# A first chunk of six tiles, with x turned by the vector engine and its row means taken out of the weights

## The diff under test

The first chunk has six output tiles: four as before, and two "side" tiles with their own loads of adj, splits and matmuls in the same turn. The other 20 tiles follow in four chunks of four and two of two, and the times at which pairs of finished tiles are processed are set anew. x is loaded a second time, in four block transfers per tile, and DVE turns it in 32 x 32 blocks into SBUF; PE's transposes of the normalised x go. The row means are taken out by subtracting from w its column means (a matmul with ones), and the scale of the norm goes into the scale of `zs`. Sixteen transposes of the identity stand ahead of the first matmul. The loads at the start come in another order.

```diff
-NCH = -(-NP // CW)
+SIDE = 2
+SIZES = [CT] * 5 + [2, 2]
+BASE = [sum(SIZES[:c]) + SIDE * (c > 0) for c in range(len(SIZES))]
+NCH = len(SIZES)
...
-        BZ, BN = 4, 6
+        BZ, BM = 4, 5
...
+            def load_blocks(j):
+                if j >= XB_RING:
+                    sp.wait_ge(nt_ready, j - XB_RING + 1)
+                for b in range(PLANES):
+                    sp.dma_start(x_b[b * PP:(b + 1) * PP, j % XB_RING, :].rearrange("y (g w) -> y g w", g=PLANES),
+                                 x[j * P:(j + 1) * P, b * PW:(b + 1) * PW]
+                                 .rearrange("(g y) w -> y g w", y=PP)).then_inc(xb_ld[j % XB_RING], 16)
+            def load_side(j):
+                if j >= SIDE_RING:
+                    sp.wait_ge(side_done, j - SIDE_RING + 1)
+                sp.dma_start(b_raw[:, j % SIDE_RING, :],
+                             adj_t[j * P:(j + 1) * P, CW:CW + SIDE * P]).then_inc(b_ld[j % SIDE_RING], 16)
...
-            load_x(0)
-            load_x(1)
-            for d in range(DC):
-                sp.dma_start(w_raw[:, d, :], w[d * P:(d + 1) * P, :]).then_inc(w_ld[d], 16)
+            load_blocks(0)
+            for d in range(DC):
+                sp.dma_start(w_raw[:, d, :], w.rearrange("(p c) n -> c p n", c=DC)[d]).then_inc(w_ld[d], 16)
+            load_x(0)
+            load_rows(0)
+            load_unit(0)
+            load_side(0)
...
+                pool.tensor_tensor(z_scale[:, j, :], rs[:, j, 0:1], rs[:, j, 1:2], ALU.mult).then_inc(dinv_done, 1)
...
-            def x_norm(j):
-                dve.wait_ge(rstd_done, j + 1)
-                dve.wait_ge(mv_done, j + 1)
-                dve.tensor_scalar(x_n[:, j % 2, :], x_in[:, j % X_RING, :], mv[:, j, 0:1], rs[:, j, 0:1],
-                                  ALU.subtract, ALU.mult).then_inc(xn_done, 1)
+            def turn_blocks(j):
+                dve.wait_ge(xb_ld[j % XB_RING], 16 * PLANES * (j // XB_RING + 1))
+                if j >= 2:
+                    dve.wait_ge(z_ready, j - 1)
+                dve.transpose(nt_raw[:, j % 2, :, :].rearrange("p c (g y) -> p g c y", g=PLANES),
+                              x_b[:, j % XB_RING, :].rearrange("p (g x c) -> p g c x", g=PLANES, c=DC))\
+                   .then_inc(nt_ready, 1)
...
+            def side_rest(j):
+                dve.wait_ge(b_hi_done, j + 1)
+                dve.tensor_tensor(b_lo[:, j % SIDE_RING, :], b_raw[:, j % SIDE_RING, :],
+                                  b_hi[:, j % SIDE_RING, :].bitcast(F32), ALU.subtract).then_inc(b_lo_done, 1)
+            def middle(d):
+                dve.scalar_tensor_tensor(w_raw[:, d, :], bank[BM][:, :], -1.0 / D, w_raw[:, d, :],
+                                         ALU.mult, ALU.add).then_inc(w_mid_done, 1)
...
-            def transpose_n(j):
-                pe.wait_ge(xn_done, j + 1)
-                for d in range(DC):
-                    last = pe.transpose(bank[BN + j % 2][:, d * P:(d + 1) * P], x_n[:, j % 2, d * P:(d + 1) * P],
-                                        ident[:, :])
-                last.then_inc(nt_ready, 1)
+            def column_means():
+                for d in range(DC):
+                    pe.wait_ge(w_ld[d], 16)
+                    last = pe.matmul(bank[BM][:, :], ones[:, :], w_raw[:, d, :], start=d == 0, stop=d == DC - 1)
+                last.then_inc(mean_ready, 1)
...
+            def side(j):
+                pe.wait_ge(b_lo_done, j + 1)
+                for i in range(SIDE):
+                    cols = slice(i * P, (i + 1) * P)
+                    last = three(bank[bank_no(CT + i)][:, :], b_hi[:, j % SIDE_RING, cols], b_lo[:, j % SIDE_RING, cols],
+                                 zs[:, j, 0, :], zs[:, j, 1, :], j == 0, j == NT - 1)
...
-            transpose_n(0)
-            transpose_n(1)
+            for i in range(WARM):
+                pe.transpose(bank[i % 4][:, 0:P], ident[:, :], ident[:, :])
+            column_means()
             project(0)
             for j in range(NT):
-                if j + 2 < NT:
-                    transpose_n(j + 2)
                 if j + 1 < NT:
                     project(j + 1)
                 unit(j)
+                side(j)
```

More of the change, by code:

```diff
@@ L70 @@
 CT = CW // P
-NCH = -(-NP // CW)
+SIDE = 2
+SIZES = [CT] * 5 + [2, 2]
+BASE = [sum(SIZES[:c]) + SIDE * (c > 0) for c in range(len(SIZES))]
+NCH = len(SIZES)
+assert BASE[-1] + SIZES[-1] == NT
 RING = 4
+SIDE_RING = 4
+WARM = 16
 X_RING = 3
+XB_RING = 4
 LISTS = 4
@@ L155, in build @@
         e_neg = at("e_neg", [P, 2, D], F32)
+        x_b_at = arena[0] - 4 * D * 4
         stat6 = at("stat6", [P, 2, 6], F32)
@@ L159, in build @@
         rs = at("rs", [P, NT, 2], F32)
+        z_scale = at("z_scale", [P, NT, 1], F32)
         deg = at("deg", [P, NT, 2], F32)
@@ L229, in over @@
             return nc.alloc_sbuf_tensor_at(name, shape, dt, offset=place)
+        x_b = over("x_b", [P, XB_RING, D], F32, x_b_at)
         nt_at = arena[0]
         nt_hi = at("nt_hi", [P, 2, DC, P], F32R)
+        nt_raw = over("nt_raw", [P, 2, DC, P], F32, arena[0])
         nt_lo = at("nt_lo", [P, 2, DC, P], F32R)
@@ L238, in build @@
         phase1_end = arena[0]
+        b_raw = over("b_raw", [P, SIDE_RING, SIDE * P], F32, phase1_end)
+        b_lo = over("b_lo", [P, SIDE_RING, SIDE * P], F32R, phase1_end)
+        b_hi = over("b_hi", [P, SIDE_RING, SIDE * P], F32R, phase1_end + SIDE_RING * SIDE * P * 4)
         Y_RING = 6
@@ L306, in build @@
         x_ld = [sem(f"x_ld{i}") for i in range(X_RING)]
+        b_ld = [sem(f"b_ld{i}") for i in range(SIDE_RING)]
+        xb_ld = [sem(f"xb_ld{i}") for i in range(XB_RING)]
         x2_ld = [sem(f"x2_ld{i}") for i in range(2)]
@@ L315, in build @@
         dinv_done = sem("dinv_done")
-        xn_done = sem("xn_done")
+        mean_ready = sem("mean_ready")
+        w_mid_done = sem("w_mid_done")
         nt_ready = sem("nt_ready")
@@ L325, in build @@
         a_lo_done = sem("a_lo_done")
+        b_eye = sem("b_eye")
+        b_hi_done = sem("b_hi_done")
+        b_lo_done = sem("b_lo_done")
+        side_done = sem("side_done")
         unit_done = sem("unit_done")
@@ L403, in chunk_tiles @@
         def chunk_tiles(c):
-            return min(CT, NT - c * CT)
+            return SIZES[c]
         def first(u):
@@ L413, in on_diagonal @@
             j, c = units[u]
-            return j // CT == c
+            return BASE[c] <= j < BASE[c] + SIZES[c]
         def router_bank(p):
@@ L420, in small_bank, with on_side, tile_before @@
             return 1 if p == LAST else BS
+        def on_side(j):
+            return CT <= j < CT + SIDE
         def bank_no(t):
-            return t % N_SUM
+            if t < CT + SIDE:
+                return t if t < CT else BG + t - CT
+            return t - BASE[-1] if t >= BASE[-1] else (t - SIDE) % N_SUM
+        def tile_before(t):
+            found = [v for v in range(t) if bank_no(v) == bank_no(t)]
+            return found[-1] if found else None
         def last_unit(c):
@@ L428, in last_tile @@
         def last_tile(c):
[L429 to L438, removed]
+            return BASE[c] + SIZES[c]
+        starts = [(0, 0), (0, 9), (0, 18), (1, 3), (1, 14), (2, 0), (2, 12), (3, 0), (3, 12), (4, 0), (4, 8), (5, 0),
+                  (6, 0)]
+        pair_at = {p: last_unit(c) + v for p, (c, v) in enumerate(starts)}
+        spread = {p: 1.5 if SIZES[min(c + 1, NCH - 1)] == 2 else 1 for p, (c, v) in enumerate(starts)}
+        assert all(2 * p + 2 <= BASE[c] + SIZES[c] + SIDE * (c == 0) for p, (c, v) in enumerate(starts))
         STAGE = {"neg": 0, "elu0": 1, "elu1": 2, "norm0": 2, "norm1": 3, "xt0": 4, "xt1": 5,
                  "gate": 7, "logit": 9, "rank": 11}
-        STAGE_TURNED = {**STAGE, "store0": 3, "store1": 4, "back0": 5, "back1": 6, "turn0": 6, "xt0": 7, "turn1": 7, "xt1": 8, "gate": 9, "logit": 11, "rank": 13}
+        STAGE_TURNED = {**STAGE, "store0": 3, "store1": 4, "back0": 5, "back1": 6, "turn0": 6, "xt0": 7, "turn1": 7, "xt1": 8,
+                        "gate": 10, "logit": 12, "rank": 14}
         def stage_at(p, name):
@@ L446, in stage_at @@
                 return pair_at[p] + int(STAGE[name] * spread[p])
-            return pair_at[p] + STAGE_TURNED[name] + (p % 2 if name in ("gate", "logit", "rank") else 0)
+            return pair_at[p] + STAGE_TURNED[name]
         REACT = RING
@@ L477, in wait_unit @@
             if closes(u):
-                eng.wait_ge(bank_full, c * CT + chunk_tiles(c))
+                eng.wait_ge(bank_full, last_tile(c))
             else:
@@ L521, in load_x @@
                 if j >= X_RING:
-                    sp.wait_ge(xn_done, j - X_RING + 1)
+                    sp.wait_ge(mv_done, j - X_RING + 1)
                 sp.dma_start(x_in[:, j % X_RING, :], x[j * P:(j + 1) * P, :]).then_inc(x_ld[j % X_RING], 16)
+            def load_blocks(j):
[10 more added lines that the diff above has]
```

(138 more changed lines are left out.)

## The program it belongs to

```python
def gnn(x, adj, w):
    A = adj + eye(adj.shape[0])
    deg = sum(A, axis=1)
    d_inv_sqrt = rsqrt(deg)
    A_hat = A * d_inv_sqrt[:, None] * d_inv_sqrt[None, :]
    return elu((A_hat @ x) @ w)

x = x + gnn(layernorm(x), adj, w)
x = x + ffn(layernorm(x))      # router, top 2 of 8 experts, 512 -> 1024 -> 512
```

## Where the time went without the edit

| what | value |
|---|---|
| time, median of 3 runs | 1297.17 us (1294.86 to 1298.33) |
| profiled execution: its own time | 1291.28 us |
| profiled execution: span | 1289.2 us |
| granted TensorE clock, mean | 0.999 |
| PE busy | 1268.3 us, 98% of the span |
| DVE busy | 906.9 us, 70% |
| ACT busy | 731.6 us, 57% |
| chain that ended last, PE's share | 93% |
| DMA queue q10 (stores of the second norm and their reloads in 512-byte pieces) | 9.44 MB, 2.7% of sixteen engines' span |

### Profiler output for the unedited kernel

One profiled execution on the slowest core, in us unless ns is written; L12 is line 12 of the kernel. 1 busy time (PEld: TensorE's weight loads), 2 busy tenths in 40 slices (PEclk: granted clock), 3 DMA queues, 4 the chain that ended last, 5 costly groups with the idle time before them and its releaser, 6 DMA issues.

```text
span 1289.2 us, 22501 instructions
## 1 busy us (share of the span) xinstructions
PE 1268.3 (98%) x7363; PEld 1104.2 (86%) x7363; DVE 906.9 (70%) x1640; ACT 731.6 (57%) x1180; POOL 574.1 (45%) x623
## 2 busy tenths in 40 slices
PE   6999999999999999999999999999999999999997
PEld 5888888888888888887898999899899898898996
DVE  6555465655666555566776787978879788897985
ACT  6888842322323233233664676777667675776863
POOL 3334222112222122233432874766667566674751
PEclk9999999999999999999999999999999999999999
DMA  9999965455544455348725968385952886862331
GB/s 356 402 388 389 340 222 135 126 138 157 155 126 143 108 155 161 113 111 264 213 40 159 284 160 253 85 220 160 263 127 58 250 245 186 235 182 48 68 63 27
DMA packets 157654, 235.74 MB, mean 183 GB/s; under 512 B 40672, under 2 KB 88032, under 8 KB 157584
## 3 DMA queue, kind: packets, MB, share of 16 engines
q1 hardware_dynamic: 121632, 175.54, 42.8%
q0 software_dynamic: 22992, 49.87, 17.0%
q10 hardware_dynamic: 12960, 9.44, 2.7%
HBM read 262.55 MB, written 30.96 MB: 228 GB/s over the span
## 4 chain that ended last, share of the span: by engine, by line
PE 93%; DVE 4%; DMA 2%; issue 1%; ACT 0%; POOL 0%; SPq 0%; DVEq 0%; POOLq 0%; ACTq 0%
PE bank L1570 30%; PE bank L1572 30%; PE bank L1571 30%; PE bank L1579 1%; PE bank L1626 1%; DMA x_g<-xln,list_r 1%; DMA row_in<-adj_in 1%; DMA a_raw<-adj_t_in 1%; PE bank L1719 0%; DVE w_lo L1316 0%; PE bank L1606 0%; PE bank L1689 0%; DVE h_lo L1361 0%; DMA x_in<-x_in 0%; DVE a_lo L1136 0%
## 5 line engine op out<-in xcount | busy, mean ns | idle before, releaser
L735 POOL DMA_INDIRECT x_g<-xln,row_x x196 | 237.1, 1210 | 75.2 <-issue 48.0
L1570 PE MATMUL bank<-zs,a_hi 128*128 128x512 f32 x676 | 266.4, 394 | 0.7 <-DVE a_lo L1136 0.7
L1572 PE MATMUL bank<-zs,a_lo 128*128 128x512 f32 x676 | 263.9, 390 | 0.0
L1571 PE MATMUL bank<-zs,a_hi 128*128 128x512 f32 x676 | 263.3, 390 | 0.0
L1570 PE MATMUL bank<-xe_hi,w_hi 128*128 128x256 f32 x832 | 232.7, 280 | 0.9 <-DVE xe_lo L1329 0.6
L1572 PE MATMUL bank<-xe_hi,w_lo 128*128 128x256 f32 x832 | 230.2, 277 | 0.0
L1571 PE MATMUL bank<-xe_lo,w_hi 128*128 128x256 f32 x832 | 230.2, 277 | 0.0
L975 ACT ACTIVATE a_hi<-a_raw 128x512 fp32r<-128x512 f32 (+1 forms) x182 | 107.7, 597 | 145.0 <-PE bank L1572 92.5
L1010 ACT ACTIVATE w_hi<-w_raw 128x1024 fp32r<-128x1024 f32 x124 | 129.3, 1059 | 104.6 <-PE bank L1572 104.6
L1136 DVE TENSOR_TENSOR a_lo<-a_raw,a_hi 128x512 fp32r<-128x512 f32 (+1 forms) x182 | 116.2, 645 | 99.4 <-ACT a_hi L975 98.9
L1570 PE MATMUL bank<-w_hi,h_hi 128*128 128x512 f32 x472 | 185.7, 394 | 0.0
(11 more groups left out here) (225 smaller groups left out, 2219.6 us busy)
## 6 DMA issues: line engine op xcount, KB each, us to landing
w_raw<-we_in SPq DMA_DIRECT2D x248, 512.0 KB
row_in<-adj_in SPq DMA_DIRECT2D x52, 832.0 KB, 7.0
a_raw<-adj_t_in SPq DMA_DIRECT2D x156, 256.0 KB, 3.0
x_in<-x_in SPq DMA_DIRECT2D x52, 256.0 KB, 4.5
be_sb<-be_in POOLq DMA_DIRECT2D x31, 256.0 KB, 6.1
out_rows<-x_in POOLq DMA_DIRECT2D x26, 256.0 KB, 3.1
xln<-x_n ACTq DMA_DIRECT2D x18, 256.0 KB, 2.5
x_p<-xln ACTq DMA_DIRECT2D x72, 64.0 KB, 5.1
```

The lines of the kernel that those rows point to most:

```text
L735: pool.indirect_dma_start(out=x_g[:, b, jj, g * PW:(g + 1) * PW], out_offset=None, in_=xln_part[:, :], in_offset=bass.IndirectOffsetOnAxis ...
L1570: pe.matmul(dst, a_h, b_h, start=start, stop=False)
L1571: pe.matmul(dst, a_h, b_l, start=False, stop=False)
L1572: return pe.matmul(dst, a_l, b_h, start=False, stop=stop)
```

## Measured

The edit cost 18.9% of the run time.

The changed kernel takes 1543.53 us (median of 4 runs, 1536.07 to 1545.11), the kernel before 1297.32 us: a ratio of 1.1888, 95% interval 1.1852 to 1.1923. It is slower by 246 us; 1286 us was forecast.

A forecast was written before the change was run, and what follows sets the result against it. TensorE was taken as the limit, DMA nearly tied: 1297.2 - 10.6 (transposes) - 2 (start) = 1284.6 us, with 1.5 us allowed for the tie, giving 1286 us, likely 1278 to 1296; chance of faster by over 0.3% 0.80.

The forecast's parts named there:

- TensorE bounds the stage where the change acts: Row-tile loop: TensorE, busy 40 us in 40 with turns 5.97 us apart, was taken as the limit.
- Transposes off TensorE, 10.6 us: Row-tile loop: four x transposes, 0.44 us a turn, leave TensorE; 24 sets in the loop save 10.6 us.
- turns of 30 x 0.23 = 6.9 us: First chunk's loop: with six tiles a turn has 30 matmuls starting 0.23 us apart, 6.9 us on TensorE.
- The start gains 2 us: First projection: steps fall from 0.42 to 0.23 us and the x normalisation wait goes, despite column means; 2 us gained.
- The DMA engines tie with TensorE: Loop turn: 2.62 MB takes 6.6 us at 396 GB/s, or 6.9 with small pieces, against TensorE's 6.9; 1.5 us allowed.
- The rate of 271 GB/s for pieces of 512 bytes: Second x load: rate taken from queue q10, 9.44 MB in 2.7% of the span, giving 6.9 us a turn.
- The way named to the other side: Small pieces pull DMA to about 345 GB/s: 7.6 us a turn, 18 us lost, about 1302 us; slower given 0.08.
- The six-tile chunk only moves work: First chunk: six tiles only move sum matmuls there from a later chunk, leaving the total unchanged.
- VectorE has room: Loop: VectorE gains a block transpose and side split, loses the normalisation; busy 23 us in 40, it has room.

## Looking back

### Why the prediction was wrong

The main cause of the 246 us is the new order of the load queue in the loop over tiles. It was part of the change, and the forecast did not follow it. The queue issues x of a tile behind the adjacency rows of the tile before, and that row load waits for a row sum that itself depends, through the projection and the split of its result, on the x loaded last. So a prefetch became a closed circle of 15.7 us for each tile, where TensorE needs 6.9 us; with 32 us more ahead of the first sums, this is the 226 us that the first stage lost. With the loads of x put back ahead of the row load of tile j-3, as the kernel before had them, and nothing else changed, the time went from 1543.5 to 1345.4 us: 198 of the 246 us. With x just one row load earlier, and every byte and operation in place, it was 1368.7 us. With the order kept and the second load of x left out from the fifth tile on, it was still 1496.4 us.

Point by point:

- "TensorE bounds the stage where the change acts", and stays the limit. It bound the kernel before, full for 40 us in 40. In the changed kernel it was busy 20.1 us in the same 40. This is the step that failed: the busy share of the stage before was carried over to a kernel whose load order was different, without asking which wait ends last in it.
- Transposes off TensorE, 10.6 us, and turns of 30 x 0.23 = 6.9 us. The size of the turn is right: with the order put back and the second load left out from the fifth tile on, turns took 6.9 us and TensorE was busy for 40 us in 40.
- The start gains 2 us. In the changed kernel it lost 32 us: the first sums began at 52.5 us instead of 20.8, as the circle stands there already: loads of x wait behind row sums until 25.2 and 41.4 us. The first projection's steps did fall, from 0.42 to 0.24 us, but the second's were 0.43 us after 29.6 us in which TensorE had nothing to do. It lost 11.6 us even with the order put back and no second load from the fifth tile on: the first sums began at 32.3 us, since the x of the third tile was issued only at 14.45 us and its statistics stand ahead of the second tile's split on VectorE. That alone uses up the 10.6 us of the transposes.
- The DMA engines tie with TensorE, 6.6 to 6.9 us a turn, 1.5 us allowed. This was mis-sized. With the order put back they were the limit, full at 338 GB/s and 7.8 us a turn; leaving the second load out from the fifth tile on then saved 19.5 us (1345.4 to 1326.0). The rate of 271 GB/s for pieces of 512 bytes was read from a queue of which only half the bytes are such pieces: 72 reloads of 64 KB, beside 18 stores of 256 KB in rows of 2 KB. If the stores ran at 379 GB/s, the reloads are left with some 210 GB/s, and the turn becomes 7.2 us, no longer a tie (an estimate from the page and the trace before). The way named to the other side, small pieces that pull the stream to 345 GB/s and 7.6 us a turn, came close to this second cause in size, but the main one hid it: the changed kernel itself moved 197 GB/s in the stretch where the kernel before moved 396. And the small pieces are not all of it, since with the order put back and those pieces left out the engines moved 341 GB/s at a share of 0.96.
- The six-tile chunk only moves work. It does not come free: the stage behind it took 22 us more than the moved work explains, 24 and 26 us in the kernels with the order put back, with and without the second load. TensorE waits there for the split of adj and for the turned rows of the pairs. With the order of the load queue and the router's steps both put back, the kernel took 1365.2 us, 20 us more than with the order alone; the cause is open.
- VectorE has room. In busy time it had, 12.5 us in 40; but it works in order, and the split that TensorE needed stood behind statistics that waited 7.8 us for x in each turn. The Trainium skill, "TensorE: Matmul & The Clock Gate", section "Architectural detail: the array is 16× 32×32, not 1× 128×128", says that VectorE's and ScalarE's queues are strictly first in, first out; the trace agrees, with 125.3 us of such waits in 16 turns.

The clock made the circle longer, but did not cause it. TensorE stood idle for 6.4 us ahead of each projection (101.9 us in 16 turns), and then the steps of the projection were 0.43 us instead of 0.23, the 1.2 GHz level (granted clock 0.71 from 40 to 80 us): at most 12 x 0.2 = 2.4 us of the 15.7. With the order put back the clock of the stage was 1.00.

### What to carry to other kernels

When a diff reorders an in-order load queue, write down for each prefetch which wait stands ahead of it, and follow that wait round through the engines to the load itself. If it closes, add up the latencies, divide by the number of turns that the circle spans, and compare this with the busiest engine's turn: here 15.7 us in one turn stood against 6.9. With one turn of lead more the circle took 16.9 us for two turns, 8.4 us each, and with as much lead as before it no longer set the time. A circle can close by more than one way: moving VectorE's statistics alone gave back only 59 us, since the same late load also closed a circle through GpSimd's scales.

### What the runs showed of the hardware

The second load of x, in pieces of 512 bytes, costs more than its bytes, by an estimate. With it, and with the load queue's order put back, the full DMA engines moved 338 GB/s; without it they moved 341 GB/s at a share of 0.96, which would be 355 GB/s when full; before the change they moved 379 GB/s. The turn of 7.8 us at 338 GB/s is 2.64 MB. The 2.37 MB without the second x would take 6.3 us at 379 GB/s or 6.7 us at 355, which leaves 1.5 or 1.1 us for 0.26 MB: some 170 to 235 GB/s (an estimate from these rates), where the forecast had 271. The Trainium skill, "DMA: Bandwidth & Descriptors", section "Specifications", puts the least transfer for line rate at 512 bytes; by that the pieces would run at full rate, and the estimate from the runs is lower, though no run changed the size of the pieces alone.

VectorE's block transpose of 128 x 512 floats took 1.11 us (median 1108 ns), twice the 0.54 us of the normalisation that it replaces. An issue of a block load took 0.43 us (the median of 104), and 0.04 us passed to the next, so the four block loads of a tile put 1.9 us into the circle.
